# Graph attention over eight batches: mask bytes turned in pairs by DMA instead of TensorE and ScalarE, and the first batch's scores over four PSUM banks

## Chip, cores and metric

One core of a Trainium2 chip runs the program. The metric is device time in microseconds (us) of one execution, lower is better. The kernel before was timed in three runs: median 283.96 us, from 283.35 to 285.44.

## What is computed

For each of 8 batches with 1024 rows of 128 numbers: normalise and clip the rows to `h`, score every pair of rows, keep a pair's leaky score where the mask `adj` is 1 to 4, softmax over each row, multiply with `h`, and add x.

```python
h = jnp.maximum(_layernorm(x, axis=-1), 0.0)
def edge_score(a):
    s = jnp.einsum('bid,bjd->bij', hidden * a, hidden)
    return jax.nn.leaky_relu(s, LEAKY_SLOPE)
alpha = jnp.where(adj == 1, e0, NEG_INF)      # and so on for 2, 3, 4 with a1, a2, a3
alpha = jax.nn.softmax(alpha, axis=-1)
x = x + jnp.matmul(alpha, hidden)
```

x is (8, 1024, 128) float32, adj is (8, 1024, 1024) int32. With the inputs drawn here adj holds only 0 and 1, so only `a0` takes part.

## The kernel before

The kernel computes for a mask of zeros and ones and looks meanwhile whether any other value occurred (`odd`). At the end it decides (`decide`, `decide_sums`, `flag`) and, if need be, computes everything again by a general path that these inputs never enter. The scores are symmetric, so only tiles on and above the diagonal are computed: 4608 columns a batch in 9 *pieces* of 512 (`score`), in order 0, 1, 7, 2, 6, 3, 5, 4 of the row tiles. The float32 product is made of three rounded products (`hT_hi`, `hT_lo`, `haT_hi`, `haT_lo`).

A piece goes TensorE (`score`, L529), ScalarE (`below_zero`, L699), VectorE (`leaky_scores`, L836, with a running row maximum). After nine pieces `batch_max`, `spread_max` and `batch_shift` give the batch's shift, and ScalarE takes exponentials in five chunks (`exponential`, L704). Product *n* (tile n mod 8 of batch n div 8) is masked in two parts: `right_part` (L870) from the exponentials in SBUF, `left_part` (L876) from tiles that TensorE turned into the bank `left` (`turn_left`, L545). TensorE then adds eight blocks to `acc` (`aggregate`, L565) over a seed (`add_seed`, L559).

The mask comes as int32 in loads of 1 MB, two row tiles each, into three slots. GpSimd or ScalarE *packs* a tile to bytes (`pack`, L360, L719) in `w8`. The masking needs them transposed: TensorE turns four tiles as if four bytes were a float32 (`turn_codes`, L515, four times a batch) into the bank `turn`; ScalarE copies them to `w_t` (`keep_codes`, L714), and VectorE looks at the bank for other values (`look`, L884). A byte is the mask value plus `ZERO` = 64. `turn` serves also for the rows of h (`turn_h`, L483), which ScalarE rounds (`round_hT`) and VectorE splits (`split_hT`, L824, L826).

Everything is written out in order for each engine, with semaphores. The main loop runs over steps s = 8 to 73, with c = s div 8 and r = s mod 8: a step holds the scores of one piece of batch c (two at r = 0), right and left part of product s - 9 and aggregate s - 10, so the products run a batch and more behind the scores. SP issues all DMAs in one queue, in the order of its own list; a load of the mask waits until the slot's earlier two tiles are packed. GpSimd waits in each step for that step's right part.

## Time and profile before

| | |
|---|---|
| median of three runs | 283.96 us |
| the profiled execution | 284.95 us |
| its span in the profile | 283.2 us |
| TensorE busy | 246.1 us (87%) |
| VectorE busy | 212.6 us (75%) |
| ScalarE busy | 171.7 us (61%) |
| GpSimd busy | 158.8 us (56%) |
| mean granted TensorE clock | 0.959 of full |
| DMA packets | 25,998, 42.33 MB, 45.0% of 16 engines |

The span runs from the first to the last recorded instruction; the execution's time is 1.75 us longer. PE stands for TensorE's matmuls, PEld for its weight loads, DVE for VectorE, ACT for ScalarE, POOL for GpSimd, SPq for the queue that issues DMAs. Busy shares are means over the whole span. A float32 matmul of this kernel is recorded as two passes, so counts in the profile are twice the numbers in the code.

### The profile page before, as it was taken

To read this page: it belongs to the slowest core of one execution; us is meant where nothing else is said; L and a number is where in the kernel's file an instruction comes from. 1 tells how busy PE (TensorE), PEld (TensorE's weight loads), DVE (VectorE), ACT (ScalarE), POOL (GpSimd) and SP (SyncE) were. 2 spreads that over 40 slices of the span, in tenths; PEclk is the share of its full clock that TensorE was granted. 3 is DMA by queue.
4 is the path that set the end of the run, shared out by engine and by line. 5 is a ranking of instruction groups with operands and counts; after the bars stand their busy time and mean duration, and the time that the engine had idled before them with its cause. 6 is when DMAs were issued, how large, how long until landed. Compare 5 with 4: busy or idle time off the path is not lost.

```text
span 283.2 us, 5412 instructions
## 1 busy us (share of the span) xinstructions
PE 246.1 (87%) x1842; PEld 226.4 (80%) x1842; DVE 212.6 (75%) x530; ACT 171.7 (61%) x276; POOL 158.8 (56%) x192
## 2 busy tenths in 40 slices
PE   7776269799999999989999999999998999989970
PEld 7754148788898889979898889888997899989970
DVE  3845359987998689877996798778866896685752
ACT  1846657567667776767677776687675565446000
POOL 3797029963587648856596458555855265701500
PEclk9979558999999999999999999999999999999998
DMA  5989044666244495445734464348444610200112
GB/s 157 380 291 359 2 148 149 198 216 219 114 148 150 148 255 192 148 150 148 255 115 165 116 182 147 143 148 225 152 148 149 186 39 3 74 0 2 38 52 66
DMA packets 25998, 42.33 MB, mean 149 GB/s; under 512 B 1392, under 2 KB 17776, under 8 KB 25968
## 3 DMA queue, kind: packets, MB, share of 16 engines
q1 hardware_dynamic: 25968, 41.95, 45.0%
q8 instruction: 16, 0.26, 0.4%
q14 instruction: 14, 0.11, 0.1%
HBM read 37.75 MB, written 4.19 MB: 148 GB/s over the span
## 4 chain that ended last, share of the span: by engine, by line
PE 62%; DVE 20%; ACT 6%; issue 5%; DMA 2%; POOL 1%; SPq 1%
PE acc L565 27%; PE scores L529 16%; PE left L545 7%; PE turn L515 6%; DVE e_sb L836 5%; ACT below L699 4%; DVE haT_lo L826 3%; PE turn L483 3%; DVE pm L876 3%; DVE hT_lo L824 3%; PE acc L559 2%; DMA adj_sb<-in_adj 2%; DVE odd L884 2%; POOL w L360 1%; DVE top L849 1%
## 5 line engine op out<-in xcount | busy, mean ns | idle before, releaser
L565 PE MATMUL acc<-h_sb,pm 128*128 128x129 f32 x1024 | 125.2, 276 | 5.8 <-DVE pm L876 5.8
L565 PEld LDWEIGHTS acc<-h_sb,pm 128*128 128x128 f32 x1024 | 119.3, 192 | 8.6 <-issue 8.6
L360 POOL TENSOR_SCALAR w<-adj_sb 128x1024 int8<-128x1024 uint32 x50 | 68.5, 1382 | 49.6 <-DVE pm L870 47.5
L836 DVE CUSTOM_DVE_ANT_0 e_sb<-scores,below 128x512 f32<-128x512 f32 x72 | 49.5, 689 | 42.2 <-ACT below L699 42.1
L699 ACT ACTIVATE below<-scores 128x512 f32<-128x512 f32 x72 | 42.9, 597 | 35.4 <-PE scores L529 32.0
L870 DVE SCALAR_TENSOR_TENSOR pm<-w_t,e_sb 128x1024 f32<-128x1024 int8 (+3 forms) x64 | 60.5, 947 | 0.9 <-ACT e_sb L704 0.8
L704 ACT ACTIVATE e_sb<-e_sb,neg_shift 128x1024 f32<-128x1024 f32 (+1 forms) x40 | 42.2, 1057 | 8.1 <-DVE neg_shift L854 8.1
L529 PE MATMUL scores<-hT_hi,haT_lo 128*128 128x512 f32 (+3 forms) x96 | 39.5, 412 | 3.9 <-DVE row_max L836 3.0
L876 DVE SCALAR_TENSOR_TENSOR pm<-w_t,left 128x128 f32<-128x128 int8 (+6 forms) x56 | 38.0, 679 | 3.1 <-PE left L545 3.1
L714 ACT COPY w_t<-turn 128x512 f32<-128x512 f32 x32 | 18.8, 588 | 34.8 <-PE turn L515 34.8
L529 PE MATMUL scores<-hT_hi,haT_hi 128*128 128x512 f32 (+3 forms) x96 | 34.6, 360 | 0.0
L529 PE MATMUL scores<-hT_lo,haT_hi 128*128 128x512 f32 (+3 forms) x96 | 34.5, 359 | 0.0
L545 PE MATMUL left<-ident,e_sb 128*128 128x128 f32 x224 | 33.8, 273 | 0.1
L682 ACT ACTIVATE h_sb<-x_sb,shift,rstd 128x128 f32<-128x128 f32 x64 | 27.4, 482 | 7.3 <-POOL shift L375 7.3
L545 PEld LDWEIGHTS left<-ident,e_sb 128*128 128x128 f32 x224 | 27.0, 140 | 4.2 <-issue 0.6
L406 POOL TENSOR_TENSOR o_sb<-agg_sb,inv 128x512 f32<-128x512 f32 x14 | 16.8, 1198 | 22.0 <-DVE pm L870 22.0
L515 PE MATMUL turn<-ident,w 128*128 128x128 f32 x128 | 20.5, 285 | 8.8 <-DVE haT_lo L826 5.1
L529 PEld LDWEIGHTS scores<-hT_hi,haT_lo 128*128 128x128 f32 x96 | 19.1, 199 | 7.7 <-issue 6.5
L884 DVE SCALAR_TENSOR_TENSOR odd<-turn,odd 128x512 int32<-128x512 int32 x32 | 22.0, 687 | 4.0 <-ACT w_t L714 4.0
L515 PEld LDWEIGHTS turn<-ident,w 128*128 128x128 f32 x128 | 14.9, 146 | 11.7 <-issue 11.7
L529 PEld LDWEIGHTS scores<-hT_hi,haT_hi 128*128 128x128 f32 x96 | 19.0, 198 | 2.2
L373 POOL TENSOR_TENSOR rstd<-var_eps,neg_half 128x4 f32<-128x4 f32 x16 | 19.9, 1241 | 1.3
(75 smaller groups left out, 258.7 us busy)
## 6 DMA issues: line engine op xcount, KB each, us to landing
adj_sb<-in_adj SPq DMA_DIRECT2D x32, 1024.0 KB, 5.0
x_sb<-in_x SPq DMA_DIRECT2D x7, 512.0 KB, 6.3
out<-o_sb SPq DMA_DIRECT2D x7, 512.0 KB, 6.8
x_sb<-in_x SPq DMA_DIRECT2D x2, 256.0 KB, 3.3
out<-o_sb SPq DMA_DIRECT2D x2, 192.0 KB, 2.0
out<-o_sb SPq DMA_DIRECT2D x1, 128.0 KB, 1.8
a_col<-in_L_gnn_a SPq DMA_DIRECT2D x4, 0.5 KB, 2.4
```

The lines of the kernel that those rows point to most:

```text
L360: eng.tensor_scalar(codes_of, adj_of, 1.0, float(ZERO), ALU.mult, ALU.add).then_inc(packed, 1)
L515: ins = eng.transpose(turn[:, i * P:(i + 1) * P], w8[:, (tile + i) % W8_SLOTS, q * HALF:(q + 1) * HALF].bitcast(F32), ident[:, :])
L529: ins = eng.matmul(scores[:, i % 2, at:at + hi - lo], lhs[:, c % 2, rows], rhs[:, c % 2, cols], start=(n == 0), stop=(n == 2))
L545: ins = eng.transpose(left[:, i * P:(i + 1) * P], e_tile(b * T + i)[:, (t - i) * P:(t - i + 1) * P], ident[:, :])
L565: return eng.matmul(acc_block(i), pm[:, n % PS, i * P:(i + 1) * P], h_sb[:, n // T % HS, n % T, 0:D + 1], start=False, stop=(n % T == T - ...
L682: nc.scalar.activation(h_sb[:, c % HS, t, 0:D], x_sb[:, c % XS, t], ACT.Relu, bias=shift[:, c % 2, t:t + 1], scale=rstd[:, c % 2, t:t + 1] ...
L699: nc.scalar.activation(below[:, i % RS], scores[:, i % 2], ACT.Relu, scale=SLOPE - 1.0).then_inc(below_ready, 1)
L704: nc.scalar.activation(e_sb[:, b % 3, lo:hi], e_sb[:, b % 3, lo:hi], ACT.Exp, bias=neg_shift[:, b:b + 1]).then_inc(e_ready, 1)
L836: eng.tensor_tensor_reduce(e_piece(i), scores[:, i % 2], below[:, i % RS], 1.0, -3.0e38, ALU.add, ALU.max, row_max[:, b % 2, k:k + 1]).the ...
L870: eng.scalar_tensor_tensor(pm[:, n % PS, t * P:N], codes(n)[:, t * P:N], float(ZERO), e_tile(n), op0=ALU.subtract, op1=ALU.mult).then_inc( ...
L876: eng.scalar_tensor_tensor(pm[:, n % PS, 0:t * P], codes(n)[:, 0:t * P], float(ZERO), left[:, 0:t * P], op0=ALU.subtract, op1=ALU.mult).th ...
L884: eng.scalar_tensor_tensor(odd[:, :], turn[:, :].bitcast(I32), OTHER_BITS, odd[:, :], op0=ALU.bitwise_and, op1=ALU.bitwise_or).then_inc(od ...
```

## The change

The codes are no longer turned by TensorE. `w8` keeps plain mask values, two bytes that belong together side by side, and SP issues for every tile one transposing DMA of 128 x 512 two-byte elements from `w8` to `w_t`, which now holds two batches. `keep_codes` is gone; `look` reads `w_t` in SBUF, at r = 3, 4 (twice) and 7, directly behind the right part. Both masking parts become plain tensor-tensor multiplies. Three packs a batch are ScalarE's instead of two, none of the first ten tiles. GpSimd waits also for the looks. The pieces of batch 0 go over four banks (two of `scores`, two of `acc`), and the two halves of batch 1's h use two banks. The products of batch 0 come one step earlier than before, product 0's right part ahead of the loop; after them one step has none. a1, a2 and a3 are loaded later, as they are needed for the general path only, and `decide` stands two steps later, with one more operation on `odd`.

```diff
-ZERO = 64
-OTHER_BITS = 0x3E3E3E3E
+OTHER_BITS = -0x01010102
...
-    W8_SLOTS = 16
+    W8_SLOTS = T
...
+    LOOKS = {3: (0,), 4: (1, 2), 7: (3,)}
...
+    def at_step(s, lag):
+
+        if 0 <= s - lag + 1 < T:
+            return s - lag + 1
+        return s - lag if T <= s - lag < G else None
...
-        return g % T in (1, 7) and g != 1 and g != T + 1
+        return g % T in (1, 6, 7) and g > T + 1
...
-        w_t = sb("w_t", [P, 2, N])
+        w_t = sb("w_t", [P, 2, HT, N], I16)
...
+        FIRST_SCORES = (scores[:, 0], scores[:, 1], acc[:, 0], acc[:, 1])
...
-            return w_t[:, n % T // HT].bitcast(I8).rearrange("p (v e) -> p v e", e=4)[:, :, n % HT]
+            t = n % T
+            return w_t[:, n // T % 2, t // 2].bitcast(I8).rearrange("p (v e) -> p v e", e=2)[:, :, t % 2]
+
+        def score_bank(i):
+            return FIRST_SCORES[i % 4] if i < PIECES else scores[:, i % 2]
...
-            return (w8[:, g % W8_SLOTS].rearrange("p (q w e) -> p q e w", q=2, e=4),
-                    adj_sb[:, g // 2 % ADJ_SLOTS, g % 2].rearrange("p (q e w) -> p q e w", q=2, e=4).bitcast(U32))
+            return (w8[:, g % W8_SLOTS].rearrange("p (u w e) -> p u e w", u=HT, e=2),
+                    adj_sb[:, g // 2 % ADJ_SLOTS, g % 2].rearrange("p (u e w) -> p u e w", u=HT, e=2).bitcast(U32))
...
+                def turn_codes(g):
+
+                    b, t = g // T, g % T
+                    await_packs(g)
+                    if b >= 2 and t == 0:
+
+                        eng.wait_ge(left_done, lefts_to((b - 2) * T + T - 1))
+                    eng.dma_start(w_t[:, b % 2, :, t * P:(t + 1) * P], w8[:, g % W8_SLOTS].bitcast(I16),
+                                  transpose=True).then_inc(codes_turned[g % W8_SLOTS], 16)
...
                 eng.dma_start(x_sb[:, 0, 0:HT], x_v[0, :, 0:HT]).then_inc(first_x_loaded, 16)
                 eng.dma_start(x_sb[:, 0, HT:T], x_v[0, :, HT:T]).then_inc(x_loaded[0], 16)
-                for i, a in enumerate((a0, a1, a2, a3)):
-                    eng.dma_start(a_col[:, i:i + 1], a.rearrange("(d o) -> d o", o=1)).then_inc(a_loaded, 16)
+                eng.dma_start(a_col[:, 0:1], a0.rearrange("(d o) -> d o", o=1)).then_inc(a_loaded, 16)
                 load_x(1)
-                load_adj(0)
-                load_adj(1)
-                load_x(2)
-                load_adj(2)
-                for s in range(-1, LAST):
+                for u in range(ADJ_SLOTS):
+                    load_adj(u)
+                load_adj(ADJ_SLOTS)
+                for g in range(T):
+                    turn_codes(g)
+                    if g == 1:
+                        load_x(2)
+                    if g == 3:
+                        load_adj(ADJ_SLOTS + 1)
+                load_adj(ADJ_SLOTS + 2)
+                load_x(3)
+                for i, a in enumerate((a1, a2, a3)):
+                    eng.dma_start(a_col[:, i + 1:i + 2], a.rearrange("(d o) -> d o", o=1)).then_inc(other_a_loaded, 16)
+                for u in range(ADJ_SLOTS + 3, T):
+                    load_adj(u)
+                for s in range(T, LAST):
+                    if s < G:
+                        turn_codes(s)
                     if s % 2 and (s + 7) // 2 < G // 2:
                         load_adj((s + 7) // 2)
-                    if s in (4, 10, 14):
-                        load_x({4: 3, 10: 4, 14: 5}[s])
+                    if s in (10, 14):
+                        load_x({10: 4, 14: 5}[s])
...
-                        eng.wait_ge(right_done, s - RIGHT_LAG + 1)
+
+                    n = at_step(s, RIGHT_LAG)
+                    if n is not None:
+                        eng.wait_ge(right_done, n + 1)
+                    if r in LOOKS and c <= B:
+                        eng.wait_ge(odd_ready, HT * (c - 1) + LOOKS[r][-1] + 2)
                     if s + 2 < G and not packs_on_act(s + 2):
                         pack(s + 2)
...
+                    bank = FIRST_TURN[half] if c < 2 else turn
+                    if c == 1:
+                        eng.wait_ge(lo_ready, half + 1)
+                    elif c:
                         eng.wait_ge(lo_ready, 2 * c + half)
-                        if half == 0 and c >= 2:
-                            eng.wait_ge(codes_ready, 4 * (c - 2) + 4)
-                            eng.wait_ge(odd_ready, 4 * (c - 2) + 5)
...
-                def turn_codes(c, q, half):
-
-                    tile = c * T + half * HT
-                    by_pool, by_act = packs_to(tile + HT - 1)
...
-                    for i in range(HT):
-                        ins = eng.transpose(turn[:, i * P:(i + 1) * P],
-                                            w8[:, (tile + i) % W8_SLOTS, q * HALF:(q + 1) * HALF].bitcast(F32), ident[:, :])
-                    ins.then_inc(codes_turned, 1)
...
                     eng.wait_ge(lo_ready, 2 * c + (1 if k == 0 else 2))
-                    if i >= 2:
+                    if c == 0 and i >= 4:
+                        eng.wait_ge(leaky_ready, i - 3)
+                    elif c:
                         eng.wait_ge(leaky_ready, i - 1)
+                    bank = score_bank(i)
...
-                    if LEFT_LAG <= s < G + LEFT_LAG and (s - LEFT_LAG) % T:
-                        turn_left(s - LEFT_LAG)
+                    n = at_step(s, LEFT_LAG)
+                    if n is not None and n % T:
...
-                    if s >= LAG and (s - LAG) % T == 0:
-                        add_seed((s - LAG) // T)
-                    if LAG <= s < LAST - 2:
-                        aggregate(s - LAG)
-                    elif s == LAST - 1:
-                        aggregate_last()
-                    if r in (2, 3) and c <= B:
-                        turn_codes(c - 1, 1, r - 2)
+                    n = at_step(s, LAG)
+                    if n is not None:
+                        if n % T == 0:
+                            add_seed(n // T)
+                        if n < G - 2:
+                            aggregate(n)
+                        elif n == G - 1:
+                            aggregate_last()
...
-                    if r in (6, 7) and c < B:
-                        turn_codes(c, 0, r - 6)
...
-                def keep_codes(c, q, half):
-                    eng.wait_ge(codes_turned, 4 * c + 2 * q + half + 1)
-                    if c:
-
-                        n = (c - 1) * T + q * HT + HT - 1
-                        eng.wait_ge(right_done, n + 1)
-                        eng.wait_ge(left_done, lefts_to(n))
-                    nc.scalar.copy(w_t[:, q, half * HALF:(half + 1) * HALF], turn[:, :]).then_inc(codes_ready, 1)
...
-                    nc.scalar.activation(codes_of, adj_of, ACT.Copy, bias=float(ZERO)).then_inc(packed_by_act, 1)
+                    nc.scalar.copy(codes_of, adj_of).then_inc(packed_by_act, 1)
...
-                    eng.wait_ge(codes_ready, 4 * b + 2 * (t // HT) + 2)
+                    if t == 0:
+                        for turned_codes in codes_turned:
+                            eng.wait_ge(turned_codes, 16 * (b + 1))
...
-                    eng.scalar_tensor_tensor(pm[:, n % PS, t * P:N], codes(n)[:, t * P:N], float(ZERO), e_tile(n),
-                                             op0=ALU.subtract, op1=ALU.mult).then_inc(right_done, 1)
+                    eng.tensor_tensor(pm[:, n % PS, t * P:N], codes(n)[:, t * P:N], e_tile(n), ALU.mult).then_inc(right_done, 1)
...
+
+                def look(b, u):
+
+                    i = HT * b + u
                     eng.wait_ge(odd_ready, i + 1)
-                    eng.scalar_tensor_tensor(odd[:, :], turn[:, :].bitcast(I32), OTHER_BITS, odd[:, :],
+                    eng.scalar_tensor_tensor(odd[:, :], w_t[:, b % 2, u].bitcast(I32), OTHER_BITS, odd[:, :],
...
+                    eng.wait_ge(other_a_loaded, 48)
+                    eng.tensor_scalar(neg_a[:, :], a_col[:, :], -1.0, None, ALU.mult)
...
+                    eng.tensor_scalar(odd[:, :], odd[:, :], 0.0, None, ALU.not_equal).then_inc(odd_ready, 1)
+                    eng.wait_ge(odd_ready, HT * B + 2)
...
-                    split_hT(1, half, turn[:, :])
-                look(0, 0, 0)
+                    split_hT(1, half, FIRST_TURN[half])
                 eng.wait_ge(x_loaded[2], 16)
-                for half in range(2):
-                    statistics(2, range(half * HT, (half + 1) * HT))
+                statistics(2, range(0, HT))
+                right_part(0)
+                statistics(2, range(HT, T))
                 for s in range(T, LAST):
                     c, r = s // T, s % T
-                    if RIGHT_LAG <= s < G + RIGHT_LAG:
-                        right_part(s - RIGHT_LAG)
+                    n = at_step(s, RIGHT_LAG)
+                    if n:
+                        right_part(n)
+                    if r in LOOKS and c <= B:
+                        for u in LOOKS[r]:
+                            look(c - 1, u)
...
-                    if r in (3, 4) and c <= B:
-                        look(c - 1, 1, r - 3)
-                    if r == 7 and c < B:
-                        look(c, 0, 0)
-                    if r == 0 and c <= B:
-                        look(c - 1, 0, 1)
```

TensorE in batch c = 2 from the aggregate of r = 6 to the first score of the next r = 0 (L529/L547 scores, L545/L563 turns for the left part, L565/L584 aggregates, L515 turns codes). Before:

```order
L565 MATMUL acc<-h_sb,pm 128x129 x8
L515 MATMUL turn<-ident,w 128x128 x4
L529 MATMUL scores<-hT_hi,haT_lo 128x512
L529 MATMUL scores<-hT_lo,haT_hi 128x512
L529 MATMUL scores<-hT_hi,haT_hi 128x512
L545 MATMUL left<-ident,e_sb 128x128 x6
L565 MATMUL acc<-h_sb,pm 128x129 x8
L515 MATMUL turn<-ident,w 128x128 x4
L529 MATMUL scores<-hT_hi,haT_lo 128x512
```

The same place now:

```order
L584 MATMUL acc<-h_sb,pm 128x129 x8
L547 MATMUL scores<-hT_hi,haT_lo 128x512
L547 MATMUL scores<-hT_lo,haT_hi 128x512
L547 MATMUL scores<-hT_hi,haT_hi 128x512
L563 MATMUL left<-ident,e_sb 128x128 x6
L584 MATMUL acc<-h_sb,pm 128x129 x8
L547 MATMUL scores<-hT_hi,haT_lo 128x512
```

The two groups of code turns behind the aggregates are gone; scores follow the aggregates at once.

VectorE in batch c = 3, r = 3 and 4 (`odd` is the look, `pm` a masked part, `e_sb,row_max` a leaky piece). Before:

```order
L870 SCALAR_TENSOR_TENSOR pm<-w_t,e_sb 128x768
L836 ISA e_sb,row_max<-scores,below 128x512
L836 ISA row_max 128x1
L884 SCALAR_TENSOR_TENSOR odd<-turn,odd 128x512
L876 SCALAR_TENSOR_TENSOR pm<-w_t,left 128x256
L870 SCALAR_TENSOR_TENSOR pm<-w_t,e_sb 128x640
L836 ISA e_sb,row_max<-scores,below 128x512
L836 ISA row_max 128x1
L884 SCALAR_TENSOR_TENSOR odd<-turn,odd 128x512
L876 SCALAR_TENSOR_TENSOR pm<-w_t,left 128x384
```

The same steps now:

```order
L871 TENSOR_TENSOR pm<-w_t,e_sb 128x768
L882 SCALAR_TENSOR_TENSOR odd<-w_t,odd 128x512
L835 ISA e_sb,row_max<-scores,below 128x512
L835 ISA row_max 128x1
L876 TENSOR_TENSOR pm<-w_t,left 128x256
L871 TENSOR_TENSOR pm<-w_t,e_sb 128x640
L882 SCALAR_TENSOR_TENSOR odd<-w_t,odd 128x512 x2
L835 ISA e_sb,row_max<-scores,below 128x512
L835 ISA row_max 128x1
L876 TENSOR_TENSOR pm<-w_t,left 128x384
```

The look stood behind the leaky piece; it now stands ahead of it and behind the right part, twice at r = 4, and reads `w_t`.

SP's queue over the two steps around a batch's last mask tile, now (before, only the loads, the store and the x load of these rows were there):

```order
L325 DMA adj_sb<-in_adj 128x2x1024 [waits packed_by_act,packed]
L334 DMA_TRANSPOSE w_t<-w 128x4x128 [waits packed_by_act,packed] x2
L325 DMA adj_sb<-in_adj 128x2x1024 [waits packed_by_act,packed]
L334 DMA_TRANSPOSE w_t<-w 128x4x128 [waits left_done,packed_by_act,packed]
L339 DMA out<-o_sb 128x8x128 [waits o_ready]
L312 DMA x_sb<-in_x 128x8x128 [waits o_ready]
L334 DMA_TRANSPOSE w_t<-w 128x4x128 [waits packed_by_act,packed]
L325 DMA adj_sb<-in_adj 128x2x1024 [waits packed_by_act,packed]
```

The transposes of a batch's last two tiles stand behind a load of 1 MB, and the first of the next but one batch waits for the left parts that still read its half of `w_t`.

## Rows read from the trace of the kernel before

**Rows 1.** Windows: bounds, length, busy us of PE, PEld, DVE, ACT, POOL; clock, DMA share

```profile
13.40:29.80 16.40, 11.30 (x42) 7.61 (x42) 8.89 (x28) 8.33 (x17) 12.48 (x17) 0.84 0.83 296
29.80:46.70 16.90, 9.29 (x34) 7.20 (x35) 9.86 (x31) 11.51 (x18) 6.14 (x7) 0.55 0.21 68
...
107.60:138.00 30.40, 28.62 (x225) 26.66 (x224) 25.62 (x63) 21.78 (x36) 20.10 (x25) 1.00 0.54 174
...
229.30:255.80 26.50, 25.55 (x209) 24.42 (x208) 20.30 (x40) 13.62 (x21) 12.42 (x13) 1.00 0.07 21
```

**Rows 2.** Timeline of the start: start us, duration us, engine, line, operation, [idle before]

```profile
1.77 1.92 SPq L318 DMA_DIRECT2D a_col<-in_L_gnn_a  x4
...
10.57 2.65 POOL L360 TENSOR_SCALAR w<-adj_sb 128x1024 int8<-128x1024 uint32 x2 [1.50 <-DMA adj_sb<-in_adj]
...
10.67 1.27 DVE L941 TENSOR_SCALAR neg_a<-a_col 128x4 f32<-128x4 f32 x1
...
16.41 0.69 DVE L836 CUSTOM_DVE_ANT_0 e_sb<-scores,below 128x512 f32<-128x512 f32 x1 [1.89 <-ACT below L699]
...
17.26 0.47 PE L529 MATMUL scores<-hT_hi,haT_lo 128*128 128x512 f32 x1 [1.61 <-DVE row_max L836]
...
27.02 0.69 DVE L836 CUSTOM_DVE_ANT_0 e_sb<-scores,below 128x512 f32<-128x512 f32 x1 [0.61 <-ACT below L699]
...
29.82 1.15 ACT L704 ACTIVATE e_sb<-e_sb,neg_shift 128x1024 f32<-128x1024 f32 x1 [0.53 <-DVE neg_shift L854]
...
33.13 1.08 PE L483 MATMUL turn<-ident,h_sb 128*128 128x128 f32 x4 [4.10 <-DVE haT_lo L826]
...
36.52 1.09 PE L515 MATMUL turn<-ident,w 128*128 128x128 f32 x4 [2.31 <-DVE haT_lo L826]
...
47.57 1.06 DVE L870 SCALAR_TENSOR_TENSOR pm<-w_t,e_sb 128x896 f32<-128x896 int8 x1
```

**Rows 3.** Groups by line and form, 107.6 to 138.0 us, VectorE and TensorE

```profile
L836 DVE CUSTOM_DVE_ANT_0 e_sb<-scores,below 128x512 f32<-128x512 f32 x9 | 6.2, 688 | 4.5 <-ACT below L699 4.5
L884 DVE SCALAR_TENSOR_TENSOR odd<-turn,odd 128x512 int32<-128x512 int32 x4 | 2.7, 687 | 0.0
L870 DVE SCALAR_TENSOR_TENSOR pm<-w_t,e_sb 128x896 f32<-128x896 int8 x1 | 1.9, 1893 | 0.0
L814 DVE BATCH_NORM_STATS2 stats<-x_sb 128x6 f32<-128x128 f32 x8 | 1.7, 277 | 0.0
...
L824 DVE TENSOR_TENSOR hT_lo<-turn,hT_hi 128x512 fp32r<-128x512 f32 x2 | 1.4, 686 | 0.0
L870 DVE SCALAR_TENSOR_TENSOR pm<-w_t,e_sb 128x1024 f32<-128x1024 int8 x1 | 1.2, 1220 | 0.0
...
L870 DVE SCALAR_TENSOR_TENSOR pm<-w_t,e_sb 128x512 f32<-128x512 int8 x1 | 0.8, 790 | 0.0
...
L565 PE MATMUL acc<-h_sb,pm 128*128 128x129 f32 x128 | 15.7, 276 | 0.6 <-DVE pm L876 0.6
...
L515 PE MATMUL turn<-ident,w 128*128 128x128 f32 x16 | 2.5, 276 | 0.6 <-DVE haT_lo L826 0.5
...
L483 PE MATMUL turn<-ident,h_sb 128*128 128x128 f32 x8 | 1.3, 280 | 0.6 <-DVE haT_lo L826 0.6
```

**Rows 4.** Timeline of steps r = 5, 6 and 7 in the same batch

```profile
118.00 0.48 PE L529 MATMUL scores<-hT_hi,haT_lo 128*128 128x512 f32 x1
...
122.12 0.31 PE L529 MATMUL scores<-hT_hi,haT_lo 128*128 128x128 f32 x1
...
123.90 0.69 DVE L836 CUSTOM_DVE_ANT_0 e_sb<-scores,below 128x512 f32<-128x512 f32 x1 [1.25 <-ACT below L699]
...
128.01 0.69 DVE L836 CUSTOM_DVE_ANT_0 e_sb<-scores,below 128x512 f32<-128x512 f32 x1 [1.06 <-ACT below L699]
```

**Rows 5.** The page's DMA issues: count, size, us from issue to landing

```profile
adj_sb<-in_adj SPq DMA_DIRECT2D x32, 1024.0 KB, 5.0
...
out<-o_sb SPq DMA_DIRECT2D x1, 128.0 KB, 1.8
```

83 lines of the change are left out of this document (28 added, 55 removed).

## Prediction

> **What bounds the kernel now.** The page's shares (TensorE 87% of the span, VectorE 75%) are means over stages, so I went to the windows [rows 1]. Three stages differ. From 13.4 to 46.7 us TensorE works 20.6 of 33.3 us and its granted clock falls to 0.84 and 0.55 of full: a latency-bound start. From there each batch takes 30.4 us, with TensorE busy 28.6, VectorE 25.6, ScalarE 21.8 and GpSimd 20.1: TensorE sets the pace, VectorE has 4.8 us to spare. The last batch (26.5 us) is TensorE's too, and then the pipeline drains.
>
> The timeline of the start [rows 2] shows a chain. The first leaky-ReLU (L836) runs only at 16.41, as ScalarE waits for normalisation factors queued on GpSimd behind two packs, and these behind the first adjacency load (10.57). Then TensorE waits for VectorE's row maximum (1.61 us at 17.26), because two banks hold nine pieces; the last piece's reduction ends at 27.71. The second half of batch 1's turned rows waits 4.10 us for the single bank `turn`. Two code turns follow, the first at 36.52 after 2.31 us of waiting, the second behind the first's copy and look. Step 10 begins at 47.57.
>
> **What goes from a batch.** Sixteen passes, recorded for four times four tile transposes, leave TensorE: 2.5 us, and 0.6 us of idle ahead of them [rows 3]. Its busy time falls to 28.6 - 2.5 = 26.1 us. ScalarE loses four copies and gains one pack, GpSimd loses that pack. With 21.8 and 20.1 of 30.4 us busy [rows 1] both have room, so I cost these at nothing. The cover is the rest of the step; it is thinnest for ScalarE at r=4, where `below`, an exponential, the new pack and two normalisations stand in one step, and if it went, the `below` of r=5 would be late, which opens the loop told next.
>
> VectorE keeps the same 63 instructions, so it becomes the bound. Its reads of `below` are preceded by 4.5 us of idle [rows 3]. Part of that is a loop which the change does not cut: piece of r=5, `below`, leaky, split of hT, turn of the second half (TensorE waits 0.6 for it [rows 3]), piece of r=6 and again `below`; the piece of r=6 starts 4.12 us after that of r=5 (118.00 and 122.12), and VectorE idles 1.25 us ahead of 123.90 [rows 4]. After r=6 TensorE no longer waits for the second split (0.5, the idle of L515) nor runs a quarter of the 2.5 of turns (0.6): 1.1 us, which takes the 1.06 us wait ahead of 128.01 away. At r=0 VectorE is then ahead of TensorE by about 0.9 us, and 0.2 remains at the shift. So a batch costs VectorE 25.6 + 1.25 + 0.9 + 0.2 = 28.0 us; TensorE needs 26.1 + 0.6 + 0.6 for the waits of L565 and L483 that stay [rows 3] = 27.3, less than that. **28.0 instead of 30.4: -2.4 a batch.**
>
> Two prices in this are not in the trace. (a) The look now reads two SBUF operands instead of one of PSUM. Nearest rows: 0.687 us with PSUM, 0.79 for L870 at 512 columns with two SBUF operands. I keep 0.69, as the look's 0.687 is the same shape; bounds -0.1 and +0.1 each, 0.4 a batch. (b) The products become plain multiplies with a byte stride of two: L870's 1.22 us at 1024 columns is already 1.2 ns a column, and L824, a plain tensor-tensor of 512, takes 0.686 us, as much as the three-operand look of 512. I take no gain; bounds -0.1 and +0.1 for eight, 0.8 a batch. The right part of 896 columns takes 1.89 us, 0.8 more than its columns would by the 1024 row, and one other is like it: GpSimd works beside them. GpSimd's new wait for the looks keeps its packs off them, and queued behind that wait are at most a pack and a scale, some 2.6 us in a step of 3.5, so nobody waits for GpSimd (an estimate from its 20.1 us over eight steps).
>
> **The DMA turns.** 64 transposes of 128 KB, all in SP's queue, which also issues loads and stores. Nothing in the trace turns bytes. Lower bound: 128 KB at the pace of the 1 MB loads (5.0 us from issue to landing [rows 5]), 0.6 us. Upper bound from a row: the lone 128 KB store, 1.8 us. The DMA share is 0.54 of a batch window [rows 1], 16.4 us; in a period of 28.0 there is room for 11.6, or 1.45 us a transpose. Eight of a batch at 0.6 add 4.8: hidden. I take the low end, as the source and the target are whole rows of SBUF and the loads at full stretch are the nearest stream. The last turn of a batch is issued near the end of step r=5 and is wanted at r=1, four steps or some 14 us later; ahead of it stands one load of 5.0. A load that now waits behind two turns is late by their issue, and it has three buffers.
>
> The Trainium skill speaks both ways. "Advanced Engine Details and Errata", X-Bar Transpose (TRN2), says that transposing DMAs are as fast as others; by that the turns stay hidden. "VectorE: DVE Perf Modes", The three transpose paths, gives 1309 ns for one 128x128 transpose of two-byte elements by DMA; if the four blocks of an instruction ran one after another at that price, an estimate is 5.2 us each and 42 us a batch, beyond the period. No row here decides between them.
>
> **The start.** Three loads of a columns leave the head of the queue: 3/4 of 1.92 us, so x and the adjacency come 1.4 us earlier, and the first `below` about 1.3 earlier: leaky at 15.1. The tensor_scalar of 1.27 us leaves VectorE ahead of the scores; they start about 0.5 earlier, which only helps. With four banks TensorE runs ahead and VectorE sets the pace: nine times 0.69 + 0.08, plus some 0.65 for the three small operations on the room behind piece 2, ends at 15.1 + 7.6 = 22.7 instead of 27.7 (-5.0). The exponential then starts at 24.8, haT_lo of the first half is there at 28.0 (before, the turn that waits for it came 3.3 after the exponential), of the second at 29.3, since it has its own bank. VectorE goes on: half a batch's statistics 1.25 (four of 0.277 and their aggregates [rows 3]), right part 1.22, statistics 1.25, two leaky 1.5 (34.5), right 1.0, leaky 0.8, left 0.3, statistics 1.25: step 10 begins at 37.9, and with 0.7 for GpSimd beside it at 38.6 instead of 47.57: **-9.0**. The codes: by 24.4 us 6.5 MB have landed at the window's 296 GB/s, plus 8 x 0.6 of turns: 29.2, before the right part at 30.5. The products of batch 0 are one step ahead, and step 16 is left without: a right part of 128 and a left one of 896 columns, together the 1.22 us of 1024: **-1.2**.
>
> **The sum**, on the profiled execution's 284.95 us: start -9.0; products ahead -1.2; three quarters of batch 1, -1.8; five batches, -12.0; the last batch, TensorE-bound, -2.0 (2.5 of turns, less what VectorE gives back); the drain has two turns of 0.6, half hidden, -0.6; the later decision gains an operation ahead of the last outputs, +0.4. Together -26.2: 258.8 us. The profiled execution is 0.35% above the median of the runs (283.96), so on that scale I say **258**.
>
> **Rivals.**
> 1. *Late codes*: a transpose takes 1.3 to 1.5 us. For: the start's DMA share is 0.83 already [rows 1], so the turns queue behind loads. Codes come at 24.4 + 8 x 1.4 = 35.6, five us later than wanted; the batch just holds. 263 to 268. Chance 0.20.
> 2. *VectorE gives it back*: looks and products dearer at (a) and (b)'s upper ends, 1.2 a batch, and another 0.8 us collision with GpSimd at r=4, where two looks now stand together and the haT split behind them is delayed. 7 x 1.2 to 7 x 2.0: 267 to 272. Chance 0.15.
> 3. *DMA is the bound* (slower): the turns go out in small pieces, and the sixteen engines need more than the 1.45 us each. At 1.8 us it is 16.4 + 14.4 = 30.8 a batch, and with codes at 38.8 all is eaten: about 283. At 2.5 us, 36.4 a batch: 285 - 5 + 7 x 6 = 322. It turns slower at about 1.9 us a transpose. For it: rows of two bytes are the smallest pieces of this kernel; against: the source is whole 1 KB rows. The page with 1309 ns is on this side. Chance of slower 0.12, of about even 0.03.
> 4. *The banks bring nothing*: ScalarE's `below` and not the bank is last, and the 5.0 shrinks to the 1.3 of the earlier load: 262. In the forecast's range.
>
> **Chances and range.** The forecast with rival 4 has 0.50 (own range 252 to 264; the lower end if VectorE's collisions at 896 and 640 columns vanish, 7 x 0.8). Range 251 to 272 holds it with rivals 1 and 2. Faster by over 1% 0.85, within 1% 0.03, slower 0.12; 1% is about what a measurement of this kernel can tell from no change.
>
> **What would show it.** Right: no L515 rows; a batch window of 28 us with VectorE over 90% busy and TensorE near 26; step 10 (the right part of 768 columns) at 38 to 39; granted clock near 1 after 30 us. Transposes landing in under 3 us and no VectorE wait released by them. Wrong: VectorE waiting ahead of the 1024-column right part on a DMA (rivals 1, 3), a DMA share near 1, or looks and right parts longer than 0.69 and 1.22 (rival 2).

## The result and the profile after

The changed kernel takes **260.41 us** (median of 4 runs, 259.2 to 261.18) where the kernel before takes 283.65 (median of 4 on the same chip): a ratio of 0.9166, 95% interval 0.9111 to 0.9221. The profiled execution took 261.18 us, with a span of 259.4. The same kernel, run a second time beside the later experiments, took 258.79 us (257.75 to 261.69), ratio 0.9095 (0.9031 to 0.9159). The 261.69 in that range is an execution in the slower state, and ratios are of fast executions alone. Between the two profiled executions of this kernel the first leaky-ReLU moves by 1.2 us and the first right part by 2.8; where that matters below, both are given. 258 was forecast.

The page after: busy times by engine, the granted clock in 40 slices, the hardware queue, and the groups that answer to [rows 3]. Behind the first bar stand busy us and mean ns of one, behind the second the idle time ahead.

```profile
PE 227.4 (88%) x1714; PEld 209.4 (81%) x1714; DVE 211.6 (82%) x531; ACT 153.4 (59%) x250; POOL 135.5 (52%) x186
...
PEclk9999558999999999999999999999999999999996
...
q1 hardware_dynamic: 60784, 50.35, 77.3%
...
L398 POOL TENSOR_SCALAR w<-adj_sb 128x1024 int8<-128x1024 uint32 x44 | 45.9, 1047 | 45.3 <-DVE pm L871 35.3
L835 DVE CUSTOM_DVE_ANT_0 e_sb<-scores,below 128x512 f32<-128x512 f32 x68 | 46.4, 685 | 24.6 <-ACT below L715 24.4
...
L882 DVE SCALAR_TENSOR_TENSOR odd<-w_t,odd 128x512 int32<-128x512 int32 x32 | 25.3, 790 | 0.3
...
w_t<-w SPq DMA_TRANSPOSE x64, 5.3
```

The turns of codes are gone from TensorE. In their place stand 64 transposing DMAs that take 5.3 us from issue to landing at the median. The hardware queue took 45.0% of sixteen engines' time before and takes 77.3% now. A look (L882) takes 790 ns on average, not the 687 of [rows 3]. The clock still falls to half in two slices of the start.

Three windows of the changed kernel, columns as in [rows 1]: two of the start, and a whole batch from one 1024-column right part to the next.

```profile
13.40:29.80 16.40, 8.91 (x46) 6.63 (x45) 10.93 (x30) 11.91 (x23) 12.73 (x21) 0.91 1.30 236
29.80:40.50 10.70, 6.78 (x21) 5.17 (x21) 8.48 (x35) 6.51 (x10) 8.55 (x13) 0.50 0.89 277
94.38:122.39 28.01, 26.71 (x208) 24.68 (x207) 25.23 (x64) 19.58 (x32) 16.58 (x22) 1.00 0.85 226
```

**The batch is what was forecast**: 28.01 us instead of 30.4, TensorE busy 26.71, VectorE 25.23 (90%). The DMA engines' share rises from 0.54 to 0.85, beside which no VectorE instruction of this window waits for a DMA. The share adds up the recorded times of the packets, and in the first window above it is 1.30, more than sixteen engines have. So packet times overlap, and the share is an upper measure of how busy the engines are.

**The start is not.** Its timeline, VectorE and TensorE, columns as in [rows 2]:

```profile
16.66 0.69 DVE L835 CUSTOM_DVE_ANT_0 e_sb<-scores,below 128x512 f32<-128x512 f32 x1 [2.75 <-ACT below L715]
...
33.07 1.22 DVE L871 TENSOR_TENSOR pm<-w_t,e_sb 128x1024 f32<-128x1024 int8 x1 [1.30 <-DMA w_t<-w]
...
36.22 0.77 PE L547 MATMUL scores<-hT_hi,haT_lo 128*128 128x512 f32 x1 [3.92 <-DVE row_max L835]
...
40.52 0.92 DVE L871 TENSOR_TENSOR pm<-w_t,e_sb 128x768 f32<-128x768 int8 x1
...
43.43 0.69 DVE L835 CUSTOM_DVE_ANT_0 e_sb<-scores,below 128x512 f32<-128x512 f32 x1 [1.99 <-ACT below L715]
```

The first leaky-ReLU comes no sooner than before (16.66; 16.41 in [rows 2]), the first right part waits 1.30 us for codes, and TensorE stands 3.92 us ahead of a score. The granted clock over 29.80:40.50 is 0.50, half of full speed.

A marker for the rest of the text is the start of the 1024-column right part of each batch, in us of the two profiled executions, with my own differences:

| | batch 0 | 1 | 2 | 3 | 4 | 5 | 6 | 7 | end |
|---|---|---|---|---|---|---|---|---|---|
| before | 44.63 | 74.54 | 104.96 | 135.37 | 165.79 | 196.26 | 226.66 | 252.90 | 283.2 |
| changed | 33.07 | 66.36 | 94.38 | 122.39 | 150.41 | 178.42 | 206.02 | 230.03 | 259.4 |
| gained | 11.6 | 8.2 | 10.6 | 13.0 | 15.4 | 17.8 | 20.6 | 22.9 | 23.8 |

Of the 11.6 us that the start has gained at batch 0's right part, 3.4 are lost again by batch 1's. Then come five batches with 12.46 together, the last one with 2.23, and the tail, behind the last right part of 1024 columns, with 0.9.

### The profile page after: what moved, and what is told of

It is laid out like the page before. It is cut to its first block, busy times and chain, and to the rows that moved or that the text cites. A ratio compares the mean times of both kernels' runs of the same rounds, so it can differ in the third digit from the quotient of the medians.

```text
span 259.4 us, 5160 instructions
## 1 busy us (share of the span) xinstructions
PE 227.4 (88%) x1714; PEld 209.4 (81%) x1714; DVE 211.6 (82%) x531; ACT 153.4 (59%) x250; POOL 135.5 (52%) x186
## 3 DMA queue, kind: packets, MB, share of 16 engines
q1 hardware_dynamic: 60784, 50.35, 77.3%
## 4 chain that ended last, share of the span: by engine, by line
PE 48%; DVE 28%; DMA 8%; issue 7%; ACT 3%; SPq 2%; POOL 2%; DVEq 0%
PE acc L584 26%; PE scores L547 10%; PE left L563 8%; DVE e_sb L835 7%; DMA adj_sb<-in_adj 6%; DVE pm L876 5%; DVE pm L871 5%; DVE odd L882 3%; DVE stats L813 3%; ACT below L715 2%; DMA w_t<-w 2%; PE acc L578 2%; PE turn L521 2%; DVE hT_lo L823 2%; POOL w L398 2%
## 5 line engine op out<-in xcount | busy, mean ns | idle before, releaser
L584 PE MATMUL acc<-h_sb,pm 128*128 128x129 f32 x1024 | 125.6, 276 | 1.6 <-DVE pm L876 1.3
L584 PEld LDWEIGHTS acc<-h_sb,pm 128*128 128x128 f32 x1024 | 119.8, 192 | 4.0 <-issue 4.0
L715 ACT ACTIVATE below<-scores 128x512 f32<-128x512 f32 x68 | 40.5, 597 | 60.1 <-PE scores L547 58.6
L398 POOL TENSOR_SCALAR w<-adj_sb 128x1024 int8<-128x1024 uint32 x44 | 45.9, 1047 | 45.3 <-DVE pm L871 35.3
L835 DVE CUSTOM_DVE_ANT_0 e_sb<-scores,below 128x512 f32<-128x512 f32 x68 | 46.4, 685 | 24.6 <-ACT below L715 24.4
L871 DVE TENSOR_TENSOR pm<-w_t,e_sb 128x1024 f32<-128x1024 int8 (+3 forms) x64 | 56.6, 886 | 3.4 <-ACT e_sb L720 1.7
L547 PE MATMUL scores<-hT_hi,haT_lo 128*128 128x512 f32 (+3 forms) x90 | 36.5, 406 | 8.8 <-DVE row_max L835 4.9
L876 DVE TENSOR_TENSOR pm<-w_t,left 128x128 f32<-128x128 int8 (+6 forms) x56 | 38.1, 681 | 2.7 <-PE left L563 2.5
L563 PE MATMUL left<-ident,e_sb 128*128 128x128 f32 x224 | 34.3, 276 | 6.6 <-DVE pm L876 6.4
L563 PEld LDWEIGHTS left<-ident,e_sb 128*128 128x128 f32 x224 | 26.1, 141 | 13.9 <-issue 11.4
L698 ACT ACTIVATE h_sb<-x_sb,shift,rstd 128x128 f32<-128x128 f32 x64 | 27.5, 484 | 9.0 <-POOL shift L413 9.0
L547 PE MATMUL scores<-hT_hi,haT_hi 128*128 128x512 f32 (+3 forms) x90 | 32.0, 356 | 0.0
L547 PE MATMUL scores<-hT_lo,haT_hi 128*128 128x512 f32 (+3 forms) x90 | 31.8, 353 | 0.0
L547 PEld LDWEIGHTS scores<-hT_hi,haT_lo 128*128 128x128 f32 x90 | 17.4, 194 | 11.1 <-issue 5.9
L882 DVE SCALAR_TENSOR_TENSOR odd<-w_t,odd 128x512 int32<-128x512 int32 x32 | 25.3, 790 | 0.3
L726 ACT CAST w<-adj_sb 128x1024 int8<-128x1024 uint32 x20 | 20.7, 1037 | 0.0
L547 PEld LDWEIGHTS scores<-hT_hi,haT_hi 128*128 128x128 f32 x90 | 17.4, 193 | 2.1
L450 POOL TENSOR_TENSOR o_sb<-o_sb,x_sb 128x512 f32<-128x512 f32 x14 | 18.1, 1297 | 0.5 <-DVE pm L871 0.5
L813 DVE BATCH_NORM_STATS2 stats<-x_sb 128x6 f32<-128x128 f32 x64 | 13.8, 277 | 5.3 <-DMA x_sb<-in_x 5.3
L547 PEld LDWEIGHTS scores<-hT_lo,haT_hi 128*128 128x128 f32 x90 | 17.6, 196 | 0.3
```

The lines of the kernel that those rows point to most:

```text
L398: eng.tensor_scalar(codes_of, adj_of, 1.0, 0.0, ALU.mult, ALU.add).then_inc(packed, 1)
L547: ins = eng.matmul(bank[:, at:at + hi - lo], lhs[:, c % 2, rows], rhs[:, c % 2, cols], start=(n == 0), stop=(n == 2))
L563: ins = eng.transpose(left[:, i * P:(i + 1) * P], e_tile(b * T + i)[:, (t - i) * P:(t - i + 1) * P], ident[:, :])
L584: return eng.matmul(acc_block(i), pm[:, n % PS, i * P:(i + 1) * P], h_sb[:, n // T % HS, n % T, 0:D + 1], start=False, stop=(n % T == T - ...
L698: nc.scalar.activation(h_sb[:, c % HS, t, 0:D], x_sb[:, c % XS, t], ACT.Relu, bias=shift[:, c % 2, t:t + 1], scale=rstd[:, c % 2, t:t + 1] ...
L715: nc.scalar.activation(below[:, i % RS], score_bank(i), ACT.Relu, scale=SLOPE - 1.0).then_inc(below_ready, 1)
```

## The experiments

The questions: do the turns by DMA carry the gain or the two edits of the start; why does the start give back 3.4 us; are the turns really hidden; what bounds a batch. The prediction's answer is that VectorE now sets the pace in place of TensorE, that the start is worth 9 us and the products ahead another 1.2. The rivals are late codes, and an order of the start that costs more than it brings. Each text put on record ahead of a run names its own theories A and B. Between runs I compare the time from the first leaky-ReLU to batch 1's 1024-column right part (called **the ramp**), as the moment of the first leaky itself moves with the loads (15.06 to 16.66 over all runs). In the profiled execution of the changed kernel the ramp is 66.36 - 16.66 = 49.70, in its second one 64.07 - 15.44 = 48.63. Two later runs whose edits come into play only at its end or behind it, e3 and e4, have 49.06 and 48.63: four executions of the same ramp lie within 1.1 us.

### The first scores over two banks (e1_two_banks)

```diff
-            return FIRST_SCORES[i % 4] if i < PIECES else scores[:, i % 2]
+            return scores[:, i % 2]
```

(The wait ahead of a piece is again that for the piece two before.)

> The changed kernel, but the first batch's nine pieces alternate between two banks as before. In the profile of the changed kernel these pieces take 6.8 us from the first leaky-ReLU to the end of the last (16.66 to 23.42), before they took 11.3. Theory A (the banks carry through): the last leaky ends 4.5 us later and everything behind it too, 264.9 us against 260.4. Theory B (the start hangs on the DMA'd codes, which land at 33.0 whatever the banks do): product 0 is then late by haT_lo only, about 36.4 instead of 33.07, so 3.3 us or less: 263.0 to 263.7, and VectorE does not wait for the codes any more.

Measured: 262.53 us, ratio 0.9252 (0.9226 to 0.9278). Four banks are thus worth 2 to 4 us beside products ahead, not 5: the ramp is 67.43 - 16.18 = 51.25. That is less than either theory had. The nine first pieces do take 11.3 us instead of 6.8, but the right part 0 waits for no codes now (it starts at 34.74), and from there to batch 1's right part it takes 32.7 us and not 33.3. So B's direction held, with right part 0 later by 1.7 and not 3.3.

### The products not ahead (e2_not_ahead)

```diff
-        if 0 <= s - lag + 1 < T:
-            return s - lag + 1
-        return s - lag if T <= s - lag < G else None
+        return s - lag if 0 <= s - lag < G else None
...
-                right_part(0)
...
-                    if n:
+                    if n is not None:
```

> The changed kernel, but the products of batch 0 at the same lag as all others (right part 0 in step 9). Theory A: the step that product work gives up in the start was cheap because the start is bound by latency, so it comes back as one step's worth of VectorE parts and one aggregate: +1.2 us by the prediction, up to +2.5 if TensorE's aggregate of 1.8 us counts. Theory B: the start is bound by loads and codes, so the later products hide the 1.3 us that VectorE waits for the codes: 0 to +0.5 us.

Measured: 257.21 us, ratio 0.9056 (0.9022 to 0.909), **faster than the change**, though its first leaky came late (16.47). Both expectations missed. The ramp is 63.30 - 16.47 = 46.83, 1.8 to 2.9 us shorter than the changed kernel's. Its window and the third score of steps 8 and 9, to be held against 29.80:40.50 and 36.22 above:

```profile
29.80:40.50 10.70, 7.63 (x43) 5.93 (x43) 9.72 (x39) 8.37 (x15) 7.38 (x12) 0.90 0.98 296
...
33.18 0.47 PE L545 MATMUL scores<-hT_hi,haT_lo 128*128 128x512 f32 x1 [1.36 <-DVE row_max L833]
...
33.56 1.86 DVE L869 TENSOR_TENSOR pm<-w_t,e_sb 128x1024 f32<-128x1024 int8 x1
```

VectorE takes two leaky-ReLUs ahead of right part 0, so TensorE waits 1.36 us for a bank and not 3.92. (Of the 3.92, 1.3 are right part 0's wait for late codes: in the second execution of the changed kernel, without that wait, it is 2.65.) Its granted clock over the window is 0.90 and not 0.50. Two causes are open after this run: the clock, and the order as such.

### Turns for two batches only (e3_turn_first_two)

```diff
                     b, t = g // T, g % T
                     await_packs(g)
+                    if b >= 2:
+                        return
```

(The two waits on the turns stop counting there too; batches 2 to 7 are masked with old codes.)

> Only the first two batches' codes are turned; the transposes of batches 2 to 7 and the waits for them are left out, so these batches use old codes. Theory A (the turns are hidden in the steady part, a batch is bound by VectorE with its waits): the batch window stays at 28.0 us and the time within 1 us of 260.4, while the window's DMA share falls from 0.85 to about 0.58. Theory B (they delay loads and, through GpSimd's packs and SP's order, the steps): at least 0.5 us a batch, 257 us or less.

Measured: 258.86 us, ratio 0.9134 (0.9077 to 0.9192), 1.5 below the changed kernel's first timing and equal to its second. One batch, from batch 2's right part on, with no turns in it:

```profile
92.18:120.19 28.01, 26.71 (x208) 24.67 (x207) 25.23 (x65) 19.58 (x32) 16.61 (x22) 1.00 0.58 189
```

The same 28.01 us with the DMA share at 0.58: in the steady part the turns are hidden to the last hundredth. With 48 turns fewer the queue takes 57.9% of 257.1 us, 148.9 against 78.1% of 257.0 = 200.7 in the changed kernel's second execution. That is 1.08 us of recorded packet time, shared over the sixteen engines, for a turn (1.14 from the pages of before and after).

### A normalisation one step later (e4_scale_r4)

The half of the output that GpSimd scaled at r = 3, beside VectorE's two looks of r = 4, goes to r = 4. In the changed kernel the two looks take 2.25 us beside it:

```profile
103.63 1.60 POOL L444 TENSOR_TENSOR o_sb<-agg_sb,inv 128x512 f32<-128x512 f32 x1
...
104.26 2.25 DVE L882 SCALAR_TENSOR_TENSOR odd<-w_t,odd 128x512 int32<-128x512 int32 x2
```

```diff
-                        if r == 3:
+                        if r == 4:
                             scale(b, 0)
```

> GpSimd's first scale of a batch's output moves from step r = 3 to r = 4, behind the two looks. Theory A (VectorE is the bound, and the pair of looks at r = 4 takes 2.25 us because that scale of 1.6 us runs beside it): the pair falls to 1.5 us, TensorE's wait of 0.73 us ahead of the turn for the left part goes, a batch takes 27.3 to 27.5 us, and the time is 256.5 to 258. Theory B (TensorE is the bound, or the scale now collides with the right part of r = 5): no change, within 0.7 us.

Measured: 256.79 us, ratio 0.9068 (0.9037 to 0.9098). The batch takes 27.62 us (91.49 to 119.11), a little more than the 27.3 to 27.5 of theory A. Groups of that batch, VectorE:

```profile
L835 DVE CUSTOM_DVE_ANT_0 e_sb<-scores,below 128x512 f32<-128x512 f32 x9 | 6.2, 685 | 2.5 <-ACT below L715 2.5
L882 DVE SCALAR_TENSOR_TENSOR odd<-w_t,odd 128x512 int32<-128x512 int32 x4 | 2.7, 684 | 0.0
```

All four looks take 684 ns. So a look with two operands in SBUF is as fast as one with PSUM, and what the page's mean of 790 has above that is the collision with GpSimd. Of the 0.85 us that the looks of this batch regain (4 x 0.213), 0.4 shorten the batch and 0.3 turn up as idle ahead of the leaky-ReLUs (2.5 against 2.2): VectorE is on the path, and the loop over TensorE and ScalarE is close behind.

### The clock kept up (e5_keep_clock)

```diff
+                def fill(k):
+                    for _ in range(k):
+                        eng.matmul(left[:, P:2 * P], ident[:, :], ident[:, :], start=True, stop=True)
...
+                fill(6)
                 turn_h(1, 0)
+                fill(4)
                 spread_max(0)
                 turn_h(1, 1)
+                fill(14)
...
+                    if s == T:
+                        fill(16)
```

> The changed kernel with filler matmuls (128x128, into a part of the bank of the left parts that nobody reads): 6 after the first batch's nine scores, 4 behind the first turn of batch 1, 14 behind the second, 16 in step 8. Theory A (the start lost 3.6 us against the kernel without the product ahead because TensorE idles there and its granted clock stands at 0.50 from 29.8 to 40.5 us): the granted clock of 29.80:40.50 is above 0.8, the scores of steps 9 and 10 take 0.3 instead of 0.63 us each, and from right part 0 to right part 8 it takes 30 to 32 us instead of 33.3; total 257 to 259. Theory B (the order is at fault: VectorE does right part 0 and waits for the codes ahead of the row maxima of steps 9 and 10, and step 16 gives nothing back): the clock rises and the time stays, 33 us from part 0 to part 8, total 260 to 261.

Measured: 257.9 us, ratio 0.9073 (0.9054 to 0.9092). The window of the start:

```profile
29.80:40.50 10.70, 9.87 (x75) 9.40 (x76) 8.87 (x36) 6.47 (x12) 8.39 (x12) 1.00 0.97 301
```

The clock is at 1.00, a score matmul of 512 columns takes 0.39 instead of 0.63 us, and the ramp is 63.82 - 16.22 = 47.60, 1.0 to 2.1 us shorter than with the clock at half. From right part 0 to right part 8 it takes 31.8 us, as theory A said. So the clock is one cause. e2's ramp is another 0.8 shorter, but that is less than the 1.1 by which the changed kernel's ramp moves, so no share of the order as such is shown by it. The total gains less clearly: it lies below the first timing of the changed kernel without overlap, and within the interval of its second.

### The two that gained, together (e6_not_ahead_scale_r4)

> The changed kernel with two edits together: products not ahead in the first batch, and GpSimd's normalisation of a half moved from r=3 to r=4. If the two gains are of different places (3.2 us of the start, 0.4 us of each of six batches) they add: batch period 27.6, from right part 0 to 8 about 29.4, total 254 to 255. If they overlap (both do no more than shift where GpSimd's work meets VectorE's in the start) the total is that of the better one, 256.8 to 257.2.

Measured: **255.26 us**, ratio 0.9000 (0.8973 to 0.9028), the fastest kernel here. The batch takes 27.62 us, the ramp is 62.07 - 15.67 = 46.40, from right part 0 to 8 it is 29.3: the gains are of different places. Both are in the trace in full, and the total came out a little above the 254 to 255 of a plain sum.

### GpSimd without its wait for the looks (e7_pool_no_look_wait)

```diff
-                    if r in LOOKS and c <= B:
-                        eng.wait_ge(odd_ready, HT * (c - 1) + LOOKS[r][-1] + 2)
```

> The changed kernel without GpSimd's wait for VectorE's looks ahead of its pack. Theory A (the two engines slow each other where their work meets, so that the wait is needed): at least two of the four looks of a batch take 0.9 to 1.3 instead of 0.68, the batch period rises from 28.0 to 28.5 to 29.2, total 263 to 268. Theory B (GpSimd is never in time to meet the looks, the wait costs nothing and brings nothing): period 28.0, total within 1 us of the changed kernel's, 259 to 261.

Measured: 258.55 us, ratio 0.9119 (0.9078 to 0.9159), not to be told from the changed kernel's two timings. Theory A is refuted; of B only the total held, and the batch is neither's: 27.83 us, 0.19 less. The look of r = 3 and GpSimd's pack now run together:

```profile
98.45 0.68 DVE L880 SCALAR_TENSOR_TENSOR odd<-w_t,odd 128x512 int32<-128x512 int32 x1
...
98.67 1.36 POOL L398 TENSOR_SCALAR w<-adj_sb 128x1024 int8<-128x1024 uint32 x1
...
100.00 0.81 DVE L869 TENSOR_TENSOR pm<-w_t,e_sb 128x640 f32<-128x640 int8 x1
...
100.00 1.70 POOL L444 TENSOR_TENSOR o_sb<-agg_sb,inv 128x512 f32<-128x512 f32 x1
```

The pack takes 1.36 instead of 1.05 us, the look stays at 0.68, and the 640-column right part drops from 1.00 to 0.81, as the pack, which reached 0.3 us into it before, is over when it starts. The normalisation beside it takes 1.70. So here GpSimd pays, and the wait protects nothing while the normalisation of r = 3 runs into the looks of r = 4 anyway; e11 shows where it does.

### The first adjacency load by itself (e8_hold_adj)

```diff
-                for u in range(ADJ_SLOTS):
+                load_adj(0)
+                eng.wait_ge(adj_loaded[0], 16)
+                for u in range(1, ADJ_SLOTS):
                     load_adj(u)
```

> The changed kernel, but SP issues the second and the third adjacency load only once the first has landed. Theory A (the first loads share the bandwidth of the sixteen engines, so that moving the loads of a away brought nothing): the first adjacency load lands at 9 to 10 us instead of 11.4, the first leaky-ReLU starts at 15.4 to 16.0 instead of 16.66; the later codes come 0.5 to 1 us later or the same, total 259 to 261. Theory B (the first load's landing is set by its own latency and the packs behind it): it lands at 11 or later, nothing moves, and the codes come 2 us later: total 261 to 263.

Measured: 259.88 us, ratio 0.9133 (0.9094 to 0.9173). GpSimd's first pack starts at 9.8 us (11.4 in the changed kernel's first profile, 10.15 in its second) and the first leaky at 15.08. But then

```profile
32.24 1.35 DVE L873 TENSOR_TENSOR pm<-w_t,e_sb 128x1024 f32<-128x1024 int8 x1 [3.10 <-DMA w_t<-w]
```

the codes are late by 3.10 us. The numbers are those of theory A, but they do not show it: e3 and e9, without this edit, have their first pack at 9.8 too and their first leaky at 15.09 and 15.06. What the run shows is that holding the later loads back brings nothing in total and makes the codes late; whether the first loads slow each other is not shown.

### The turns alone (e9_turns_only)

Both edits of e1 and e2 together.

> The change's turns by DMA alone: the first batch's scores over two banks as before, its products not ahead. Theory A (the turns carry the change; banks and products ahead are worth next to nothing together): batch period 28.0, total 256 to 260. Theory B (each part adds what it did when taken away alone: +2 for the banks, -3 for the products): 258.5 to 260.5, right part 0 at 33 to 35 us, right part 8 at about 65. Theory C (prediction's own terms: banks 5.0, products 1.2): 264 or more.

Measured: 259.69 us, ratio 0.9163 (0.9107 to 0.9218). The turns by DMA, and the looks, multiplies and packs that go with them, bring all or nearly all that the whole change brings. What share each of these has was not tried. The four timings as a table of ratios:

| | products ahead | not ahead |
|---|---|---|
| four banks | 0.9166 and 0.9095 | 0.9056 |
| two banks | 0.9252 | 0.9163 |

Banks: -0.009 to -0.016 with products ahead, -0.011 without, some 3 us. Products ahead: +0.009 with two banks, whose intervals do not overlap; with four, +0.011 against the first timing of the changed kernel without overlap and +0.004 against the second within it. The ramps say the same: 51.25 and 49.80 with two banks, 49.70 or 48.63 and 46.83 with four. C is wrong. A and B both fit, as they are one: each edit is worth what it did when it was taken away (B), and the two cancel (A).

### The change again (e10_change_again)

> The changed kernel itself once more, to see how far its start moves by itself. If the start depends on when the loads and turns happen to land, its first leaky-ReLU lies anywhere from 15.2 to 16.7 us and right part 0 from 30 to 33, but right part 8 and the total hold within 1.5 us (259 to 261.2); the period stays 28.02. If the landing times are fixed, the first leaky-ReLU is again within 0.2 of 16.66.

Measured: 258.79 us (257.75 to 261.69), just below the 259 to 261.2 named. Its start and its window of it:

```profile
15.44 0.69 DVE L835 CUSTOM_DVE_ANT_0 e_sb<-scores,below 128x512 f32<-128x512 f32 x1 [1.66 <-ACT below L715]
...
30.28 1.23 DVE L871 TENSOR_TENSOR pm<-w_t,e_sb 128x1024 f32<-128x1024 int8 x1
...
33.43 0.77 PE L547 MATMUL scores<-hT_hi,haT_lo 128*128 128x512 f32 x1 [2.65 <-DVE row_max L835]
...
41.15 0.69 DVE L835 CUSTOM_DVE_ANT_0 e_sb<-scores,below 128x512 f32<-128x512 f32 x1 [2.50 <-ACT below L715]
...
29.80:40.50 10.70, 8.05 (x37) 6.96 (x36) 8.30 (x31) 5.16 (x9) 9.51 (x12) 0.58 1.03 327
```

The loads landed a microsecond sooner, so right part 0 waits for no codes and comes 2.8 us earlier. The clock is near half again (0.58), TensorE's third score waits 2.65 us, and the leaky-ReLU of step 10 waits 2.50 us for its `below`. At batch 1's right part 2.3 of the 2.8 us are left. So late codes are a matter of single executions; the low clock is in both.

### The three together, and the fillers once more (e11, e12)

The version of e6 without GpSimd's wait for the looks:

> Products not ahead, GpSimd's normalisation at r=4, and no wait of GpSimd for the looks. The last lets GpSimd start its pack earlier in r=3 and took 0.19 us from each batch when it was done alone. If that gain came from GpSimd's normalisation meeting the 640-column right part less, the move to r=4 has taken it already: period 27.6, total 254.8 to 255.5. If it is one of its own: period 27.4, total 253.5 to 254.5.

Measured: 256.18 us, ratio 0.901 (0.8956 to 0.9064); the batch takes 27.70 us, 0.08 more than e6. Neither expectation held, and the rows say why:

```profile
100.72 2.13 DVE L878 SCALAR_TENSOR_TENSOR odd<-w_t,odd 128x512 int32<-128x512 int32 x2
...
100.88 1.42 POOL L442 TENSOR_TENSOR o_sb<-agg_sb,inv 128x512 f32<-128x512 f32 x1 [0.85 <-DVE pm L867]
```

The wait was what kept the moved normalisation behind the two looks of r = 4. Without it the two meet again, and the pair takes 2.13 us where it took 1.41 in e6. The 640-column right part, 1.00 in e6, is 0.81 here as in e7. One gain is had for the other.

The version of e6 with the fillers of e5:

> The fastest version so far (products not ahead, normalisation at r=4) with the filler matmuls of the run that kept the clock. Theory A (the clock is one cause of the start's loss and still costs this version something: its page shows one slice at 0.5 and one at 0.9): granted clock 0.98 or more over the whole span, right part 8 about 0.5 to 1 us sooner after the first leaky-ReLU than 46.4 us, total 254 to 255. Theory B (without the products ahead, VectorE sets the pace of the start, the clock is free and the fillers only stand in TensorE's way): 46.4 to 47.5 us, total 255 to 256.5.

Measured: 256.27 us, ratio 0.8999 (0.8974 to 0.9025), with a granted clock of 0.99 over the whole span; the ramp is 63.86 - 16.45 = 47.41, 1.0 longer than e6's (one execution each; the totals do not differ beyond their intervals). Theory B: with the products in their old place a full clock buys nothing. With fillers in both, the ramp is 47.60 with the products ahead (e5) and 47.41 without: at a full clock nothing of the order's loss can be seen.

## Why the prediction held, and where it did not

**What a batch loses: right in size, with two errors that cancel (next paragraph).** Said: 28.0, VectorE the bound; measured 28.02 from marker to marker, 12.46 us in five batches (12.0 said). VectorE's loop at r = 6 kept its wait of 1.24 us (1.25 in [rows 4]), and the wait of r = 7 is gone. e4 shows VectorE on the path: 0.85 us less of its work made a batch 0.40 shorter. TensorE was busy 26.71, not 26.1: it lost 1.9 us and not the 2.5 of the rows of L515. Why is open. The waits of L563 (1.2 idle) fill the rest.

**Prices (a) and (b): they cancel.** A look costs 0.684, as taken, but for a collision that rival 2 had named with its place: the two looks of r = 4 take 2.25 instead of 1.4 beside GpSimd. It is paid back by the right parts, on which I had taken no gain: the 896-column one takes 1.63 (1.89 in [rows 3]), the 512-column one 0.68 (0.79), and, most of all, the 640-column one of r = 4, the "one other" of the prediction, 1.00. Before and now:

```profile
114.25 1.69 DVE L870 SCALAR_TENSOR_TENSOR pm<-w_t,e_sb 128x640 f32<-128x640 int8 x1
...
103.34 1.00 DVE L871 TENSOR_TENSOR pm<-w_t,e_sb 128x640 f32<-128x640 int8 x1
```

At r = 4 VectorE's collision with GpSimd has moved from the right part (0.69 less) to the looks behind it (0.85 more). VectorE's sum is 25.2 (25.6 said). That the two nearly cancel was luck.

**The DMA turns: hidden, but not at the price taken.** I took 0.6 us of sixteen engines; in recorded packet time it is 1.08 to 1.14, between the bounds of 0.6 and 1.8 and under the room of 1.45. As packet times overlap, this is an upper figure for what a turn takes from the engines. The argument with the room held, the nearest row was not near: the queue's packets rose by 34816 and its bytes by 8.4 MB, so a turn goes out in 544 packets of 241 bytes on average. In e3 the batch was the same with and without turns. The landing in under 3 us was wrong (5.3 at the median). What the Trainium skill says in "Advanced Engine Details and Errata", X-Bar Transpose (TRN2), that these DMAs are as fast as others, the traces do not bear out in packet time: before, 41.95 MB took 45.0% of 283.2 us, so 128 KB of plain transfer took 0.40 us, a third of a turn. Four blocks at the 1309 ns of "VectorE: DVE Perf Modes", The three transpose paths, would be an estimate of 5.2 us for an instruction. The median landing is of that size, but the quickest landed in 2.4 us, so the four blocks do not run one after another at that price.

**The start: the term was too large.** Said: step 10 at 38.6, measured 40.52 (gain 7.0 instead of 9.0), and 37.73 in the second execution. The first leaky was said for 15.1, as the loads leave 1.4 us earlier; it came at 16.66 in one execution and 15.44 in the other. x and the adjacency were issued 1.4 us sooner, but statistics on the second x load start at 7.80 and 7.28 us (7.74 before), and the first pack at 11.36 and 10.15 (10.57 before). Over all runs with these loads the pack's start goes from 9.8 to 11.4. So little or nothing of the 1.4 arrived; why, the runs do not show. Four banks brought the nine pieces from 11.3 to 6.8 us, more than the 7.6 said, but only some 3 us of these 4.5 stay.

**The products ahead: the wrong sign.** Said -1.2; measured +1 to +3. The working moved 1.2 us of VectorE from one step to another and left out who waits for what is now behind them: the leaky-ReLUs of steps 8 and 9, hence TensorE's third score (3.92 us, or 2.65 where the codes were in time, against 1.36 in e2), hence a low clock till 40.5. e5 shows that the clock carries 1.0 to 2.1 us of it; with fillers in both orders the ramps are the same within 0.2. How the loss divides beyond that is not shown: without GpSimd's wait for the looks the two orders have the same ramp too, 47.94 in e7 and 47.92 in e11, one execution each. The comparison does not rest on the changed kernel's two timings alone: with the later normalisation in both, e4 has a ratio of 0.9068 and e6, without products ahead, 0.9000, and their intervals do not overlap. I had forecast a clock near 1 after 30 us, and that sign failed; e5's fillers in the gaps brought it back. The marker of batch 1 gained 8.2 us where 12.0 were said (9.0 + 1.2 + 1.8). Of the 3.8 missing, 1.9 are missing at step 10 already, and 1.9 between it and the marker; in the second execution the first part is -0.8 and the second 2.4. So this is the step that failed: **the price of the products ahead, a term with the wrong sign**, and in the profiled execution the landing of the first loads beside it.

**Last batch and tail**: 2.23 (2.0 said) and 0.93 (0.2 said, -0.6 + 0.4). The later decision costs nothing: its operations fit into VectorE's wait for the last matmuls, and from the last left part to the flag it takes 7.47 us before and now.

The sum said -26.2 and the profiled executions differ by 284.95 - 261.18 = 23.8: short by 3.8 in the start, over by 1.4 behind it. That the total came within 1% of the forecast owes something to these errors' opposite signs. 260.41 lies 2.4 above the 258. Rival 1 holds in part (1.30 us of waiting for codes, in one of two executions); rival 3 is refuted by e3. Rival 4 (262) is wrong in its reason: the banks bring 3 us, and 260 came out since something else took as much.
